# An adaLN block with routed experts on one Trainium2 core: in each expert block the tokens become the stationary operand and the middle is turned on TensorE

## The chip, the cores and the metric

One NeuronCore of a Trainium2 chip runs the whole program, in float32 throughout. The metric is device time in microseconds (us) of one execution. Five engines work side by side, each through its own instruction stream in order, and they meet at semaphores: TensorE (PE; its weight loads are listed apart as PEld), VectorE (DVE), ScalarE (ACT), GpSimd (POOL) and SyncE (SP), which here only issues DMAs.

## The reference, cut to what matters

The first half (a layer norm, a linear attention with a convolution, a gate) isn't touched. The second half is a layer norm followed by a mixture of experts on 4 x 1024 = 4096 tokens of width 256. Each token goes to 6 of 32 experts, and there is a shared expert that all tokens pass.

```python
# x: 4096 tokens x 256; E = 32 experts, I = 128, TOP_K = 6
routing_weights = softmax(x @ router_weight.T)
_, top_idx = top_k(routing_weights + e_score_bias, TOP_K)
top_w = take_along_axis(routing_weights, top_idx); top_w = top_w / top_w.sum(...)
combine = zeros((T, E)).at[arange(T)[:, None], top_idx].add(top_w)
gu = einsum('th,eih->tei', x, gate_up_proj)      # 256 -> 2 * 128 for an expert
gate, up = split(gu, 2, axis=-1)
hmid = silu(gate) * up                           # the "middle", 128 wide
y = einsum('tei,ehi->teh', hmid, down_proj)      # 128 -> 256
out = einsum('teh,te->th', y, combine) + shared_out
```

## The kernel before, in words

The kernel routes each token into rows of its experts in device memory (`expert_rows`), sorted by expert, and then works through BLOCKS = 224 blocks of 128 rows, each block with one expert. All 32 experts' weights stay in SBUF in `wall` (per expert 512 columns of gate and up, for two halves c of the 256 input features, and 256 columns of down). A table that is made on the chip gives each block's expert and first row, so every engine that needs an expert's number loads it into a register first (`expert_of`, line 362, a TENSOR_LOAD).

One block j passes these stations:

- SP loads its 128 rows into a ring of BUF = 8 buffers `xb` (line 441), once `weigh` of block j - 8 is done. GpSimd also scatters rows of the last batch among the first 96 blocks (line 512).
- `turn_block(j)`, PE: two 128x128 transposes of the rows into `ps_narrow[j % 2]` (line 1293).
- `copy_block(j)`, ACT: both into SBUF, `xbt` (line 851).
- `copy_weights(j)`, ACT: the expert's 512 gate and up columns from `wall` to `wgu`, four buffers, three blocks ahead (line 863).
- `gate_up(j)`, PE: four matmuls (line 1304). The stationary operand is a 128x128 piece of the weights, the moving one the 128 tokens. The gate then lies in columns 0 to 127 and up in columns 128 to 255 of `ps_wide[0][j % 2]`, features on the partitions.
- `silu(j)`, ACT (line 857), and `middle(j)`, DVE, which multiplies by up (line 1793) into `hmid[j % 2]`, features on the partitions, as `down` wants it for its stationary operand.
- `down(j)`, PE: one matmul (line 1312), `hmid` stationary, the 256 columns of the down weights moving, into `ps_wide[1][j % 2]`.
- `weigh(j)`, DVE: the row numbers of the outputs are copied to `dest` (line 1801), then the result is multiplied by each row's routing weight into `yb` (line 1803). GpSimd puts it out with an indirect DMA (line 609).

The order on each engine is written out by hand in `steps`, one step for each block. PE: `turn_block(j + 1)`, `gate_up(j)`, `down(j - 1)`. ACT: `copy_block(j + 1)`, `copy_weights(j + 3)`, `silu(j)`. DVE: `middle(j)`, `weigh(j - 1)`. A group is UNROLL = 16 steps. Groups 0 to 6 and 13 are written out, groups 7 to 12 are a loop on the chip (`Fori`), on every engine. In groups 3 to 6 there is also a "unit" of the shared expert: 16 passes of PE after step 6 (line 1327), 8 passes after step 10 (line 1336), an operation on DVE after step 8 (line 1809) and two after step 12 (lines 1818 and 1819). Small steps that make the second half of the table (lines 1744 to 1784 on DVE) stand between the first groups.

Each float32 matmul shows in the trace as two passes (two LDWEIGHTS and two MATMUL records), each transpose as one. After the last block the outputs of the 6 experts of each token are loaded back and summed (lines 1384, 1863 to 1872).

Of the kernel before, what the change touches and what calls it, by code (L numbers as in the profile page):

```python
# [10 lines left out]
ALU = mybir.AluOpType  # L11
# [4 lines left out]
P = 128  # L16
B, S, D = 4, 1024, 256
H, DK = 8, 32
HW = DK // 2
C = D // P  # L20
# [13 lines left out]
DOWN = C * 2 * I  # L34
# [41 lines left out]
def adaln_block_kernel(nc, x, w_q, w_k, w_v, w_g, w_o, lepe_w, lepe_b, w_router, e_bias, w_experts,  # L76
                       w_sg, w_su, w_sd, c_t, w_mod, rope_dim, consts, rank_consts, out):
    ctx = ExitStack()
    with ctx:
# [6 lines left out]
        def sem(name):  # L86
            return ctx.enter_context(nc.semaphore(name))
# [107 lines left out]
        wgu = take(4, DOWN, overlay=h2_at)  # L195
# [128 lines left out]
        s_wgu = sem("s_block_weights_copied")  # L324
        s_y, s_yc = sem("s_down"), sem("s_down_weighted")
        s_dest = sem("s_dest")
# [39 lines left out]
        def _(sp):  # L366
# [116 lines left out]
            with sp.Fori(HALFWAY + 1 + BUF, ROUNDS - 1) as g:  # L483
                load_blocks(g, False)
# [21 lines left out]
        def _(pool):  # L506
# [98 lines left out]
            for j in range(BLOCKS):  # L605
                u = j % UNROLL
                pool.wait_ge(s_dest, j + 1)
                pool.wait_ge(s_yc, j + 1)
                nc.gpsimd.indirect_dma_start(outs, bass.IndirectOffsetOnAxis(ap=dest[:, u:u + 1], axis=0),  # L609
                                             yb[u], None, bounds_check=last_out,  # L610
                                             oob_is_err=False).then_inc(s_put[u], 16)
                n = AHEAD + j // EVERY
                if j % EVERY == EVERY - 1 and n < TILES * TOPK:
                    scatter_row(B - 1, n)

        @block.scalar
        def _(act):
# [235 lines left out]
            def silu(j, u, early):  # L853
                act.wait_ge(s_gu, j + 1)
                if not early:
                    act.wait_ge(s_hm, j - 1)
# [13 lines left out]
            def steps(g, first, last, with_unit=False):  # L870
                for u in range(UNROLL):
                    j = g * UNROLL + u
                    if not (last and u == UNROLL - 1):
                        copy_block(j + 1, u + 1, first and u == 0)
                    if not (last and u >= UNROLL - 3):
                        copy_weights(j + 3, u + 3, first and u == 0)
                    silu(j, u, first and u < 2)
                    if u == 7 and with_unit:
                        unit_silu(g - FIRST_UNIT)
# [3 lines left out]
            copy_block(0, 0, True)  # L883
            act.wait_ge(s_wall, 16 * E)
            act.wait_ge(s_sd, BEFORE)
            for j in range(3):
                copy_weights(j, j, True)
            steps(0, True, False)
            for g in range(1, G // 2):
                steps(g, False, False, g >= FIRST_UNIT)  # L890
            with act.Fori(G // 2, G - 1) as g:
                steps(g, False, False)
            steps(G - 1, False, True)
# [14 lines left out]
        def _(pe):  # L908
# [375 lines left out]
            def turn_block(j, n, u, early, ends):  # L1284
                if ends:
                    pe.wait_ge(s_xb_end[u], 16)
                else:
                    pe.wait_ge(s_xb[u], (n + 1) * 16)
                if not early:
                    pe.wait_ge(s_xbc, j - 1)  # L1290
                rows_in = xb_end if ends else xb
                for c in range(C):
                    last = nc.tensor.transpose(ps_narrow[:, u % 2, c * P:(c + 1) * P], rows_in[:, u, c * P:(c + 1) * P], ident)  # L1293
                last.then_inc(s_xbt, 1)

            def gate_up(j, u, early):
                pe.wait_ge(s_xbc, j + 1)
                pe.wait_ge(s_wgu, j + 1)
                if not early:
                    pe.wait_ge(s_hm, j - 1)  # L1300
                for half in range(2):
                    for c in range(C):
                        first = c * 2 * I + half * I
                        last = mm(ps_wide[:, 0, u % 2, half * P:(half + 1) * P], wgu[:, u % 4, first:first + I],  # L1304
                                  xbt[:, u % 2, c * P:(c + 1) * P], start=(c == 0), stop=(c == C - 1))
                last.then_inc(s_gu, 1)

            def down(j, e, u, early):
                pe.wait_ge(s_hm, j + 1)
                if not early:  # L1310
# [29 lines left out]
            def steps(g, first, last, with_unit=False):  # L1340
                for u in range(UNROLL):
                    j = g * UNROLL + u
                    if not (last and u == UNROLL - 1):
                        turn_block(j + 1, g * LAPS + (u + 1) // BUF, (u + 1) % BUF, first and u == 0,
                                   last and u + 1 >= UNROLL - BUF)
# [11 lines left out]
            turn_block(0, 0, 0, True, False)  # L1357
# [3 lines left out]
            steps(0, True, False)  # L1361
            pe.wait_ge(s_sx, BEFORE)
            count(1, ps_kv)
            for g in range(1, G // 2):
                steps(g, False, False, g >= FIRST_UNIT)
# [4 lines left out]
            with pe.Fori(G // 2, G - 1) as g:  # L1370
                steps(g, False, False)
            steps(G - 1, False, True)
            down(BLOCKS - 1, expert_of(PE, BLOCKS - 1), (BLOCKS - 1) % 2, False)


# [29 lines left out]
        def _(dve):  # L1405
# [382 lines left out]
            def middle(j, u, early):  # L1788

                dve.wait_ge(s_hs, j + 1)  # L1790
                if not early:
                    dve.wait_ge(s_y, j - 1)
                v.tensor_tensor(hmid[:, u % 2, :], hsil[:, u % 2, :], ps_wide[:, 0, u % 2, P:2 * P], ALU.mult).then_inc(s_hm, 1)  # L1793

            def weigh(j, e, n, u, ends):

                rows_in = xb_end if ends else xb

                if not (isinstance(n, int) and n == 0):
                    dve.wait_ge(s_put[u], n * 16)  # L1800
                v.tensor_copy(dest[:, u:u + 1], rows_in[:, u % BUF, bass.ds(e + D + E, 1)]).then_inc(s_dest, 1)  # L1801
# [19 lines left out]
            def steps(g, first, last, with_unit=False):  # L1821
                expert = {}
                if not first:
                    expert[-1] = expert_of(DVE, g * UNROLL - 1)
# [12 lines left out]
                return expert  # L1837
# [6 lines left out]
            steps(0, True, False)  # L1844
            count_blocks(1, ps_kv)
            for g in range(1, G // 2):
                steps(g, False, False, g >= FIRST_UNIT)
# [5 lines left out]
            with dve.Fori(G // 2, G - 1) as g:  # L1853
                steps(g, False, False)
            expert = steps(G - 1, False, True)
            weigh(BLOCKS - 1, expert[UNROLL - 1], G - 1, UNROLL - 1, True)
# [94 lines left out]
```

## Time and profile before

| | us |
|---|---|
| median of 3 runs (lowest, highest) | 809.26 (809.04, 810.2) |
| the profiled execution's own time | 808.89 |
| its span, first to last instruction | 807.1 |
| expert blocks, first `gate_up` to last `down` | 369.0 to about 739 |
| PE busy / DVE / ACT / POOL | 739.7 / 485.6 / 447.9 / 411.2 |

The profile is of one execution. A line of a timeline or of the chain begins with the start in us from the first instruction, then the duration in us; where lines are merged, x2 or x8 is the number of records. PE's matmuls overlap: a record of 0.38 us may begin 0.22 us after the one ahead of it. So the step of the pipeline is read from starts, not from durations. The granted clock is TensorE's, as a share of 2.4 GHz.

### The profile page before, as it was taken

The numbers are of one execution on the slowest core, as the hardware profiler recorded it, in microseconds if no ns is written. First come the engines' busy times: TensorE is split into PE (matmuls) and PEld (weight loads), VectorE is DVE, ScalarE is ACT, GpSimd is POOL, SyncE is SP. The second block draws the span as 40 slices with busy tenths as digits, with TensorE's granted clock in tenths as the row PEclk, the third lists the DMA queues.
The fourth block names the chain that finished last, engine by engine and source line by source line (L and its number), as shares of the span: only waits on it lengthen the run. The fifth ranks groups of instructions, "written<-read, shape, count | busy, mean of one in ns | idle before, by whom it ended". The sixth has DMA issues, their size and how long they took to land.

```text
span 807.1 us, 16747 instructions
## 1 busy us (share of the span) xinstructions
PE 739.7 (92%) x4326; PEld 583.7 (72%) x4327; DVE 485.6 (60%) x1330; ACT 447.9 (56%) x1170; POOL 411.2 (51%) x420
## 2 busy tenths in 40 slices
PE   4996999999999999919999999999999999999992
PEld 4664657657666656508999999999999999997551
DVE  3656589879988862814554444444444444446698
ACT  5276564675556345205777665665777777773000
POOL 0000000057777777777777777774666666655000
PEclk9999799999999999969999999999999999999998
DMA  9400001024234798636778876675675666668994
GB/s 334 147 0 1 1 0 53 1 105 168 114 124 174 241 376 332 226 146 222 211 241 262 277 240 223 227 242 177 196 247 174 193 213 199 183 209 330 389 415 186
DMA packets 82598, 157.34 MB, mean 195 GB/s; under 512 B 14427, under 2 KB 55520, under 8 KB 82401
## 3 DMA queue, kind: packets, MB, share of 16 engines
q1 hardware_dynamic: 58336, 95.68, 37.0%
q0 software_dynamic: 19968, 56.67, 17.7%
q10 hardware_dynamic: 4224, 4.19, 1.5%
q8 instruction: 29, 0.48, 0.3%
q14 instruction: 41, 0.33, 0.2%
HBM read 87.10 MB, written 73.56 MB: 199 GB/s over the span
## 4 chain that ended last, share of the span: by engine, by line
PE 74%; DVE 10%; POOL 8%; issue 3%; ACT 3%; DMA 1%; SPq 0%; ACTq 0%; DVEq 0%; POOLq 0%
PE ps_wide L1304 25%; PE ps_wide L1312 12%; PE ps_wide L1072 8%; POOL expert_rows L512 8%; PE ps_narrow L1293 6%; PE ps_wide L1065 2%; DVE arena L1863 2%; PE ps_kv L1327 2%; PE ps_wide L947 2%; PE ps_wide L1094 2%; PE ps_narrow L1023 1%; PE ps_narrow L1085 1%; PE ps_kv L1094 1%; PE ps_wide L1080 1%; PE ps_wide L1243 1%
## 5 line engine op out<-in xcount | busy, mean ns | idle before, releaser
L512 POOL DMA_INDIRECT expert_rows<-arena,slot_i x192 | 193.2, 1006 | 224.9 <-DVE arena L1611 159.8
L609 POOL DMA_INDIRECT expert_outs<-arena,dest x224 | 217.8, 972 | 105.4 <-issue 66.5
L1304 PE MATMUL ps_wide<-arena 128*128 128x128 f32 x1792 | 237.0, 275 | 1.3 <-ACT arena L863 1.3
L1304 PEld LDWEIGHTS ps_wide<-arena 128*128 128x128 f32 x1792 | 217.8, 192 | 1.7 <-issue 1.5
L1793 DVE TENSOR_TENSOR arena<-arena,ps_wide 128x128 f32<-128x128 f32 x224 | 64.5, 288 | 188.6 <-ACT arena L857 126.1
L863 ACT COPY arena<-arena 128x512 f32 x224 | 138.4, 619 | 33.7 <-issue 12.6
L851 ACT COPY arena<-ps_narrow 128x256 f32<-128x256 f32 x224 | 83.3, 372 | 101.4 <-PE ps_narrow L1293 99.6
L1312 PE MATMUL ps_wide<-arena 128*128 x448 | 134.3, 382 | 0.4 <-DVE arena L1793 0.4
L1803 DVE TENSOR_SCALAR arena<-ps_wide,arena 128x256 f32<-128x256 f32 x224 | 107.3, 479 | 1.1 <-issue 0.6
L1293 PE MATMUL ps_narrow<-cst,arena 128*128 128x128 f32 x448 | 86.1, 274 | 16.9 <-DMA arena<-expert_rows 16.9
L1293 PEld LDWEIGHTS ps_narrow<-cst,arena 128*128 128x128 f32 x448 | 62.7, 141 | 40.3 <-DMA arena<-expert_rows 18.2
L1072 PE MATMUL ps_wide<-arena 128*128 128x512 f32 x168 | 76.8, 605 | 2.8 <-DVE arena L1506 2.8
L1312 PEld LDWEIGHTS ps_wide<-arena 128*128 128x128 f32 x448 | 68.0, 192 | 1.2 <-issue 1.0
L857 ACT ACTIVATE arena<-ps_wide 128x128 f32<-128x128 f32 x224 | 60.6, 270 | 2.1 <-PE ps_wide L1304 2.1
L1072 PEld LDWEIGHTS ps_wide<-arena 128*128 128x128 f32 x168 | 32.0, 194 | 39.5 <-issue 39.0
L1617 DVE SCALAR_TENSOR_TENSOR arena<-arena 128x1024 f32<-128x1024 f32 x32 | 39.6, 1278 | 0.2
L669 ACT ACTIVATE arena<-x,arena 128x256 f32<-128x256 f32 x56 | 28.3, 594 | 9.7 <-DVE arena L1429 9.7
L1801 DVE CAST dest<-arena 128x1 uint32 x224 | 32.9, 147 | 0.2 <-issue 0.2
L947 PE MATMUL ps_wide<-arena 128*128 128x512 f32 x72 | 32.9, 596 | 0.0
L1529 DVE TENSOR_TENSOR arena<-ps_wide,arena 128x1024 f32<-128x1024 f32 x8 | 9.8, 1225 | 33.1 <-PE ps_wide L1072 30.8
L1065 PE MATMUL ps_wide<-arena 128*128 128x256 f32 x128 | 28.9, 379 | 0.0
L1065 PEld LDWEIGHTS ps_wide<-arena 128*128 128x128 f32 x128 | 24.1, 190 | 5.3 <-issue 2.4
(237 smaller groups left out, 962.2 us busy)
## 6 DMA issues: line engine op xcount, KB each, us to landing
arena<-expert_rows SPq DMA_DIRECT2D x224, 160.0 KB, 2.7
arena<-expert_outs SPq DMA_DIRECT2D x48, 512.0 KB, 12.1
arena<-w_experts SPq DMA_DIRECT2D x32, 384.0 KB, 8.9
expert_rows<-pad_row SPq DMA_DIRECT2D x33, 160.0 KB, 1.8
out<-x ACTq DMA_DIRECT2D x8, 512.0 KB, 10.0
expert_outs<-arena,dest POOLq DMA_INDIRECT x224
x<-x SPq DMA_DIRECT2D x3, 1024.0 KB, 10.9
h_cols<-arena SPq DMA_DIRECT2D x6, 512.0 KB, 3.4
```

What stands on the lines that cost most here:

```text
L512: nc.gpsimd.indirect_dma_start(rows, bass.IndirectOffsetOnAxis(ap=slots_i[b % 2][:, t, k:k + 1], axis=0), hrows[b % 2][:, t, :], None, bou ...
L609: nc.gpsimd.indirect_dma_start(outs, bass.IndirectOffsetOnAxis(ap=dest[:, u:u + 1], axis=0), yb[u], None, bounds_check=last_out, oob_is_er ...
L851: nc.scalar.copy(xbt[:, u % 2, :], ps_narrow[:, u % 2, 0:C * P]).then_inc(s_xbc, 1)
L857: nc.scalar.activation(hsil[:, u % 2, :], ps_wide[:, 0, u % 2, 0:P], ACT.Silu).then_inc(s_hs, 1)
L863: nc.scalar.copy(wgu[:, u % 4:u % 4 + 1, :], wall[:, bass.ds(e, 1), 0:DOWN]).then_inc(s_wgu, 1)
L1065: last = mm(ps_wide[:, slot, i // 2, (i % 2) * D:(i % 2 + 1) * D], lhs[:, c, first:first + P], w[:, c, :], start=(c == 0), stop=(c == C - 1))
L1072: last = mm(ps_wide[:, slot, m], w[:, c, m * P:(m + 1) * P], rhs[:, c, hf * HALF:(hf + 1) * HALF], start=(c == 0), stop=(c == C - 1))
L1293: last = nc.tensor.transpose(ps_narrow[:, u % 2, c * P:(c + 1) * P], rows_in[:, u, c * P:(c + 1) * P], ident)
L1304: last = mm(ps_wide[:, 0, u % 2, half * P:(half + 1) * P], wgu[:, u % 4, first:first + I], xbt[:, u % 2, c * P:(c + 1) * P], start=(c == 0 ...
L1312: mm(ps_wide[:, 1, u % 2, 0:D], hmid[:, u % 2, :], wall[:, bass.ds(e, 1), DOWN:DOWN + D], start=True, stop=True).then_inc(s_y, 1)
L1793: v.tensor_tensor(hmid[:, u % 2, :], hsil[:, u % 2, :], ps_wide[:, 0, u % 2, P:2 * P], ALU.mult).then_inc(s_hm, 1)
L1803: v.tensor_scalar(yb[u], ps_wide[:, 1, u % 2, 0:D], rows_in[:, u % BUF, bass.ds(e + D, 1)], None, ALU.mult).then_inc(s_yc, 1)
```

## The change

- In `gate_up` the operands trade places: a block's turned tokens (`xbt`, 128x128 for each c) are stationary, and the expert's weights pass as the moving operand, 256 columns at once (gate and up together), straight from `wall`. There are two matmuls in the place of four, and `copy_weights` with `wgu` is gone.
- The result, and so `hmid`, now has tokens on the partitions. So PE transposes it (`turn_mid`, into columns 256 to 383 of the bank that `down` writes), and ACT copies it to SBUF (`copy_mid` into `hmid_t`). `down` uses `hmid_t`.
- The hand order has one more stage. PE: `turn_block(j + 1)`, `gate_up(j)`, `turn_mid(j - 1)`, `down(j - 2)`. ACT: `copy_block(j + 1)`, `silu(j)`, `copy_mid(j - 1)`. DVE: `weigh(j - 2)`, `middle(j)`, so the two have also changed their order within a step.
- Waits that other waits imply are dropped, among them `s_xbc` ahead of `turn_block`, `s_hm` and `s_wgu` ahead of `gate_up`, `s_yc` ahead of `down`, `s_y` ahead of `middle`, `s_dest` on GpSimd.
- The loops on the chip are written out.
- PE loads the block's expert number ahead of `gate_up` now, since `gate_up` reads `wall` at that number.

```diff
-            def copy_block(j, u, early):
+            def copy_block(j, u):
                 act.wait_ge(s_xbt, j + 1)
-                if not early:
-
-                    act.wait_ge(s_gu, j - 1)
...
-            def copy_weights(j, u, early):
-                e = expert_of(ACTE, j)
-                if not early:
-                    act.wait_ge(s_gu, j - 3)
-                nc.scalar.copy(wgu[:, u % 4:u % 4 + 1, :], wall[:, bass.ds(e, 1), 0:DOWN]).then_inc(s_wgu, 1)
+            def copy_mid(j):
+                act.wait_ge(s_hmt, j + 1)
+                nc.scalar.copy(hmid_t[:, j % 2, :], ps_wide[:, 1, j % 2, D:D + P]).then_inc(s_hmc, 1)
...
-            def gate_up(j, u, early):
+            def gate_up(j, e):
                 pe.wait_ge(s_xbc, j + 1)
-                pe.wait_ge(s_wgu, j + 1)
-                if not early:
-                    pe.wait_ge(s_hm, j - 1)
-                for half in range(2):
-                    for c in range(C):
-                        first = c * 2 * I + half * I
-                        last = mm(ps_wide[:, 0, u % 2, half * P:(half + 1) * P], wgu[:, u % 4, first:first + I],
-                                  xbt[:, u % 2, c * P:(c + 1) * P], start=(c == 0), stop=(c == C - 1))
+                for c in range(C):
+                    last = mm(ps_wide[:, 0, j % 2, 0:2 * I], xbt[:, j % 2, c * P:(c + 1) * P],
+                              wall[:, bass.ds(e, 1), c * 2 * I:(c + 1) * 2 * I], start=(c == 0), stop=(c == C - 1))
                 last.then_inc(s_gu, 1)
 
-            def down(j, e, u, early):
+            def turn_mid(j):
                 pe.wait_ge(s_hm, j + 1)
-                if not early:
-                    pe.wait_ge(s_yc, j - 1)
-                mm(ps_wide[:, 1, u % 2, 0:D], hmid[:, u % 2, :], wall[:, bass.ds(e, 1), DOWN:DOWN + D],
+                nc.tensor.transpose(ps_wide[:, 1, j % 2, D:D + P], hmid[:, j % 2, :], ident).then_inc(s_hmt, 1)
+
+            def down(j, e):
+                pe.wait_ge(s_hmc, j + 1)
+                mm(ps_wide[:, 1, j % 2, 0:D], hmid_t[:, j % 2, :], wall[:, bass.ds(e, 1), DOWN:DOWN + D],
                    start=True, stop=True).then_inc(s_y, 1)
...
-                    gate_up(j, u, first and u < 2)
-                    if u or not first:
-                        down(j - 1, expert_of(PE, j - 1), (u - 1) % 2, first and u < 3)
+                    expert[j] = expert_of(PE, j)
+                    gate_up(j, expert[j])
+                    if j:
+                        turn_mid(j - 1)
+                    if j > 1:
+                        down(j - 2, expert.pop(j - 2))
...
-                    expert[u] = expert_of(DVE, j)
-                    middle(j, u, first and u < 2)
-                    if u:
-                        weigh(j - 1, expert[u - 1], g, u - 1, last and u - 1 >= UNROLL - BUF)
-                    elif not first:
-                        weigh(j - 1, expert[-1], g - 1, UNROLL - 1, False)
+                    expert[j] = expert_of(DVE, j)
+                    if j > 1:
+                        weigh(j - 2, expert.pop(j - 2), last and u - 2 >= UNROLL - BUF)
+                    middle(j, u)
```

One step on PE before, late in group 6. The names in brackets are the semaphores that an instruction waits for; ISA is an instruction of PE's sequencer (a wait, or the arithmetic of an address), TENSOR_LOAD the load of the expert's number.

```order
L1293 MATMUL ps_narrow<-cst,arena 128x128 [waits s_block_copied,s_block_in5]
L1293 MATMUL ps_narrow<-cst,arena 128x128
L1304 MATMUL ps_wide<-arena 128x128 [waits s_mid,s_block_weights_copied,s_block_copied]
L1304 MATMUL ps_wide<-arena 128x128 x3
L362 TENSOR_LOAD table
L1312 ISA [waits s_down_weighted,s_mid]
L1312 MATMUL ps_wide<-arena 128x256
```

The same step after the change; the line numbers are those of the changed kernel (1280 is `turn_block`, 1286 `gate_up`, 1292 `turn_mid`, 1296 `down`).

```order
L1280 MATMUL ps_narrow<-cst,arena 128x128 [waits s_block_in6]
L1280 MATMUL ps_narrow<-cst,arena 128x128
L361 TENSOR_LOAD table
L1286 ISA [waits s_block_copied]
L1286 MATMUL ps_wide<-arena 128x256
L1286 ISA
L1286 MATMUL ps_wide<-arena 128x256
L1292 MATMUL ps_wide<-cst,arena 128x128 [waits s_mid]
L1296 ISA [waits s_mid_copied]
L1296 MATMUL ps_wide<-arena 128x256
```

Four matmuls of 128 moving columns have become two of 256, a transpose that waits for the middle stands between them and `down`, and the load of the expert's number has moved ahead of `gate_up`.

DVE in two steps of group 6 before: the middle stands ahead of the weighing of the block before it.

```order
L1793 TENSOR_TENSOR arena<-arena,ps_wide 128x128 [waits s_down,s_silu]
L1801 ISA [waits s_outputs_put12]
L1801 COPY dest<-arena 128x1
L1803 ISA [waits s_down]
L1803 TENSOR_SCALAR arena<-ps_wide,arena 128x256
L362 TENSOR_LOAD table
```

The same engine there after the change (1790 and 1792 are `weigh`, 1781 is `middle`).

```order
L361 TENSOR_LOAD table
L1790 ISA [waits s_outputs_put13]
L1790 COPY dest<-arena 128x1
L1792 ISA [waits s_down]
L1792 TENSOR_SCALAR arena<-ps_wide,arena 128x256
L1781 TENSOR_TENSOR arena<-arena,ps_wide 128x128 [waits s_silu]
```

The weighing of block j - 2, with its wait for `down(j - 2)`, has moved ahead of the middle of block j.

## Rows read from the trace of the kernel before

**Rows 1.** The page: the span, and busy time of each engine.

```profile
span 807.1 us, 16747 instructions
PE 739.7 (92%) x4326; PEld 583.7 (72%) x4327; DVE 485.6 (60%) x1330; ACT 447.9 (56%) x1170; POOL 411.2 (51%) x420
```

**Rows 2.** The chain that ended last, over two blocks: start, duration, what ran.

```profile
501.78 0.22 PE ps_narrow L1293 x2
502.00 0.89 PE ps_wide L1304 x8
502.89 0.43 PE ps_wide L1312 x2
503.32 0.22 PE ps_narrow L1293 x2
```

**Rows 3.** Busy time of 96 blocks (groups 7 to 12): engines in order, clock, DMA share, GB/s.

```profile
core 0: us, PE busy (x) PEld busy (x) DVE busy (x) ACT busy (x) POOL busy (x), PEclk, DMA share, GB/s
566.00:714.00 148.00, 147.96 (x1149) 138.07 (x1148) 72.23 (x288) 111.45 (x288) 92.86 (x96) 1.00 0.65 196
```

**Rows 4.** The chain elsewhere: 16 passes of 256 columns, 12 passes of 512 columns.

```profile
455.86 3.45 PE ps_kv L1327 x16
34.71 5.15 PE ps_wide L1072 x12
```

**Rows 5.** Instructions of lines 1290, 1300 and 1311 (PE's sequencer): count, min/median/max ns.

```profile
L1290 PEldq EVENT_SEMAPHORE  x216: 51/51/51, 369.0 to 734.0; - x108
L1300 PEldq EVENT_SEMAPHORE  x216: 51/51/51, 371.5 to 735.5; - x108
L1311 PEldq EVENT_SEMAPHORE  x216: 51/51/51, 373.2 to 737.4; - x108
```

**Rows 6.** The timeline of a block's step: start, duration, engine, instruction.

```profile
600.89 0.37 ACT L851 COPY arena<-ps_narrow 128x256 f32<-128x256 f32 x1 [0.48 <-PE ps_narrow L1293]
600.41 0.44 PE L1293 MATMUL ps_narrow<-cst,arena 128*128 128x128 f32 x2
601.58 0.60 PE L1312 MATMUL ps_wide<-arena 128*128 x2
```

**Rows 7.** The timeline of the last block, after which PE and DVE wait for each other.

```profile
738.34 0.69 PE L1312 MATMUL ps_wide<-arena 128*128 x2 [0.35 <-DVE arena L1793]
739.19 0.48 DVE L1803 TENSOR_SCALAR arena<-ps_wide,arena 128x256 f32<-128x256 f32 x1 [0.48 <-PE ps_wide L1312]
```

**Rows 8.** DVE's timeline in two steps with work of the shared expert.

```profile
462.79 0.48 DVE L1803 TENSOR_SCALAR arena<-ps_wide,arena 128x256 f32<-128x256 f32 x1
463.18 0.68 DVE L1809 TENSOR_TENSOR arena<-arena,ps_kv 128x512 f32<-128x512 f32 x1
470.93 0.69 DVE L1818 TENSOR_TENSOR ps_kv<-ps_kv,mod_row 128x512 f32<-128x512 f32 x1
471.65 0.69 DVE L1819 TENSOR_TENSOR x<-x,ps_kv 128x512 f32<-128x512 f32 x1
472.26 0.28 DVE L1793 TENSOR_TENSOR arena<-arena,ps_wide 128x128 f32<-128x128 f32 x1
472.45 0.14 DVE L1801 CAST dest<-arena 128x1 uint32 x1
472.52 0.47 DVE L1803 TENSOR_SCALAR arena<-ps_wide,arena 128x256 f32<-128x256 f32 x1
```

**Rows 9.** The timeline of the first blocks.

```profile
368.81 1.22 DVE L1496 TENSOR_TENSOR x<-x,ps_kv 128x1024 f32<-128x1024 f32 x1
369.00 1.13 PE L1304 MATMUL ps_wide<-arena 128*128 128x128 f32 x8 [1.28 <-ACT arena L863]
371.33 0.69 PE L1312 MATMUL ps_wide<-arena 128*128 x2
```

**Rows 10.** The page's DMA issues: KB each, us to landing; and what line 1293 waited for.

```profile
arena<-expert_rows SPq DMA_DIRECT2D x224, 160.0 KB, 2.7
  DMA arena<-expert_rows: 35.1, 3
```

**Rows 11.** Instructions of line 362, PE's load of an expert's number: min/median/max ns.

```profile
L362 PEldq TENSOR_LOAD <-table x224: 296/305/900, 370.2 to 737.0; - x112
```

More of the change, by code:

```diff
@@ L194, in adaln_block_kernel @@
         rden_x = take(TILES, P, overlay=h2_at + TILES * D // 2, rows_=TILES * H)
-        wgu = take(4, DOWN, overlay=h2_at)
+        hmid_t = take(2, P, overlay=h2_at)
         hrow_at = at[0]
@@ L482, in _ @@
                     load_h2(LAST[g - HALFWAY - 1])
-            with sp.Fori(HALFWAY + 1 + BUF, ROUNDS - 1) as g:
+            for g in range(HALFWAY + 1 + BUF, ROUNDS - 1):
                 load_blocks(g, False)
@@ L843, in _, with silu @@
                 shared_silu(i)
[L846 removed]
+            def copy_block(j, u):
                 act.wait_ge(s_xbt, j + 1)
[L848 to L850 removed]
                 nc.scalar.copy(xbt[:, u % 2, :], ps_narrow[:, u % 2, 0:C * P]).then_inc(s_xbc, 1)
[L853 removed]
+            def silu(j, u):
                 act.wait_ge(s_gu, j + 1)
[L855 to L856 removed]
                 nc.scalar.activation(hsil[:, u % 2, :], ps_wide[:, 0, u % 2, 0:P], ACT.Silu).then_inc(s_hs, 1)
[L859 to L863 removed]
+            def copy_mid(j):
+                act.wait_ge(s_hmt, j + 1)
+                nc.scalar.copy(hmid_t[:, j % 2, :], ps_wide[:, 1, j % 2, D:D + P]).then_inc(s_hmc, 1)
             def unit_silu(n):
@@ L868, in unit_silu, with steps @@
                 nc.scalar.activation(unit_mid, ps_kv[:, 0].rearrange("p (c n) -> p c n", c=C), ACT.Silu).then_inc(s_us, 1)
-            def steps(g, first, last, with_unit=False):
+            def steps(g, last, with_unit=False):
                 for u in range(UNROLL):
@@ L873, in steps @@
                     if not (last and u == UNROLL - 1):
[L874 to L877, printed above, removed]
+                        copy_block(j + 1, u + 1)
+                    silu(j, u)
+                    if j:
+                        copy_mid(j - 1)
                     if u == 7 and with_unit:
@@ L882, in _ @@
             act.wait_ge(s_slot, B + 1)
[L883 to L888, printed above, removed]
-            for g in range(1, G // 2):
[L890 to L893, printed above, removed]
+            copy_block(0, 0)
+            steps(0, False)
+            for g in range(1, G // 2):
+                steps(g, False, g >= FIRST_UNIT)
+            for g in range(G // 2, G - 1):
+                steps(g, False)
+            steps(G - 1, True)
+            copy_mid(BLOCKS - 1)
             def put_out(n):
@@ L1280, in _, with turn_block @@
             rounds(pe, body)
-            def turn_block(j, n, u, early, ends):
+            def turn_block(n, u, ends):
                 if ends:
@@ L1338, in unit_down, with steps @@
                 last.then_inc(s_ud, 1)
-            def steps(g, first, last, with_unit=False):
+            expert = {}
+            def steps(g, last, with_unit=False):
                 for u in range(UNROLL):
@@ L1343, in steps @@
                     if not (last and u == UNROLL - 1):
-                        turn_block(j + 1, g * LAPS + (u + 1) // BUF, (u + 1) % BUF, first and u == 0,
-                                   last and u + 1 >= UNROLL - BUF)
-                    gate_up(j, u, first and u < 2)
-                    if u or not first:
-                        down(j - 1, expert_of(PE, j - 1), (u - 1) % 2, first and u < 3)
+                        turn_block(g * LAPS + (u + 1) // BUF, (u + 1) % BUF, last and u + 1 >= UNROLL - BUF)
+                    expert[j] = expert_of(PE, j)
+                    gate_up(j, expert[j])
+                    if j:
+                        turn_mid(j - 1)
+                    if j > 1:
+                        down(j - 2, expert.pop(j - 2))
                     if u == 6 and with_unit:
@@ L1356, in _ @@
             shared_up(3)
-            turn_block(0, 0, 0, True, False)
+            turn_block(0, 0, False)
             shared_down(3)
@@ L1360, in _ @@
             G = BLOCKS // UNROLL
-            steps(0, True, False)
+            steps(0, False)
             pe.wait_ge(s_sx, BEFORE)
@@ L1364, in _ @@
             for g in range(1, G // 2):
-                steps(g, False, False, g >= FIRST_UNIT)
+                steps(g, False, g >= FIRST_UNIT)
                 if g == 1:
@@ L1369, in _ @@
                     find(1, ps_kv)
[L1370 to L1373, printed above, removed]
+            for g in range(G // 2, G - 1):
+                steps(g, False)
+            steps(G - 1, True)
+            turn_mid(BLOCKS - 1)
+            down(BLOCKS - 2, expert[BLOCKS - 2])
+            down(BLOCKS - 1, expert[BLOCKS - 1])
             def sum_planes(n):
@@ L1786, in _, with middle, weigh @@
             rounds(dve, body)
-            def middle(j, u, early):
+            def middle(j, u):
                 dve.wait_ge(s_hs, j + 1)
[L1791 to L1795, printed above, removed]
+                v.tensor_tensor(hmid[:, u % 2, :], hsil[:, u % 2, :], ps_wide[:, 0, u % 2, I:2 * I], ALU.mult).then_inc(s_hm, 1)
+            def weigh(j, e, ends):
                 rows_in = xb_end if ends else xb
-                if not (isinstance(n, int) and n == 0):
+                n, u = j // UNROLL, j % UNROLL
+                if n:
                     dve.wait_ge(s_put[u], n * 16)
-                v.tensor_copy(dest[:, u:u + 1], rows_in[:, u % BUF, bass.ds(e + D + E, 1)]).then_inc(s_dest, 1)
+                v.tensor_copy(dest[:, u:u + 1], rows_in[:, u % BUF, bass.ds(e + D + E, 1)])
                 dve.wait_ge(s_y, j + 1)
@@ L1819, in unit_add, with steps @@
                 v.tensor_tensor(part, part, by_tile, ALU.add).then_inc(s_ux, 1)
[L1821 to L1824, printed above, removed]
+            expert = {}
+            def steps(g, last, with_unit=False):
                 for u in range(UNROLL):
                     j = g * UNROLL + u
-                    expert[u] = expert_of(DVE, j)
-                    middle(j, u, first and u < 2)
-                    if u:
-                        weigh(j - 1, expert[u - 1], g, u - 1, last and u - 1 >= UNROLL - BUF)
-                    elif not first:
-                        weigh(j - 1, expert[-1], g - 1, UNROLL - 1, False)
+                    expert[j] = expert_of(DVE, j)
+                    if j > 1:
+                        weigh(j - 2, expert.pop(j - 2), last and u - 2 >= UNROLL - BUF)
+                    middle(j, u)
                     if u == 8 and with_unit:
@@ L1836, in steps @@
                         unit_add(g - FIRST_UNIT)
-                return expert
             G = BLOCKS // UNROLL
@@ L1843, in _ @@
             shared_add(3)
-            steps(0, True, False)
+            steps(0, False)
             count_blocks(1, ps_kv)
             for g in range(1, G // 2):
-                steps(g, False, False, g >= FIRST_UNIT)
+                steps(g, False, g >= FIRST_UNIT)
                 if g == 1:
@@ L1852, in _ @@
             dve.wait_ge(s_table, 3)
[L1853 to L1856, printed above, removed]
+            for g in range(G // 2, G - 1):
+                steps(g, False)
+            steps(G - 1, True)
+            weigh(BLOCKS - 2, expert[BLOCKS - 2], True)
+            weigh(BLOCKS - 1, expert[BLOCKS - 1], True)
             def add_planes(n):
```

7 lines of the change are left out of this document (1 added, 6 removed).

## The prediction, written before the changed kernel ran

> **What bounds the kernel now.** The table of engines comes first: PE is busy 92% of the span [rows 1]. A busy PE can still hide waits, so the chain that ended last comes next. In the expert blocks it holds nothing but PE: two transposes, eight passes of `gate_up`, two of `down`, and the next block's transposes begin at once [rows 2]. From transpose to transpose that is 503.32 - 501.78 = 1.54 us, and 96 blocks take 148.00 us with PE busy for 147.96 of them at the full clock [rows 3]: 1.542 us each. I take 1.545 as the step before, 224 of them.
>
> Now what fills the step. Eight passes of 128 columns take 0.89 us, 0.111 each; two passes of 256 take 0.43, 0.216 each; a transpose takes 0.11 [rows 2]. Elsewhere 16 passes of 256 take 3.45 us (0.216 each), and 12 passes of 512 take 5.15 (0.429 each) [rows 4]. The price of a pass doubles with its columns and has almost no fixed part. So PE is held by the columns that stream through it, not by how many weights are loaded or how many instructions there are. 0.89 + 0.43 + 0.22 = 1.54: no gap is left.
>
> **The change part by part.**
>
> *Weights 256 wide.* Eight passes of 128 columns become four of 256: 4 x 0.216 = 0.86 in place of 0.89 us. The columns are the same, 1024, so only 0.03 us is gained.
>
> *The middle turned on PE.* One more pass of 128 columns, 0.11 us, as `turn_block`'s are [rows 2]. The streaming step becomes 0.22 + 0.86 + 0.11 + 0.43 = 1.62 us. PE has no idle time to hide it, so 0.08 x 224 = 18 us is the least that the change should cost.
>
> *The copy of weights dropped.* ACT is busy for 111.45 of 148 us [rows 3], so it was not the bound; it gains room that nobody waits for. The new `copy_mid` is half as wide as `copy_block`, which takes 0.37 us [rows 6], and it has almost a step's time before `down` needs it. Nothing for either.
>
> *The implied waits dropped.* Three instructions of PE's sequencer go, of 51 ns each [rows 5]. The matmuls ahead of them fill the time without a gap [rows 2], so the sequencer runs ahead and they are hidden. Nothing.
>
> *The loops written out.* 96 blocks inside the loop took 1.542 us each [rows 3], those written out ahead of it 1.54 [rows 2]. Nothing.
>
> *The new order on DVE.* This term makes the forecast. `middle(j)` now stands behind `weigh(j - 2)`, and that waits for `down(j - 2)`, the last work of step j on PE. What is queued behind the waiting instruction is the very `middle(j)` for which PE's `turn_mid(j)` waits in step j + 1, and the next `down` stands behind that. This closes a ring that goes round once in a step. From `down(j - 2)`'s first pass:
> - both passes of `down` to their end: 0.60 us [rows 6];
> - the end of `down` to the start of the weighing: the last block's ended at 738.34 + 0.69 = 739.03, the weighing began at 739.19 [rows 7]: 0.16;
> - the start of the weighing to the start of what follows on DVE: 463.18 - 462.79 = 0.39 [rows 8];
> - the middle: 0.29 (0.28 in [rows 8]);
> - the signal to the next engine: transposes that ended at 600.85 released the copy at 600.89 [rows 6]: 0.04;
> - a weight load that had to wait, ahead of its pass: the pair of `down` that waited took 0.69 where the others take 0.60 [rows 6, 7]: 0.09;
> - the pass of `turn_mid`, 0.11, and then the next `down` begins.
>
> The sum is 1.68 us. It is more than the 1.62 that PE streams, so the ring, not the streaming, sets the step, and PE shows a hole of 0.06 us ahead of each `turn_mid`. `silu(j)` isn't in the ring: `gate_up(j)` ends ahead of `down(j - 2)`. The blocks cost (1.68 - 1.545) x 224 = 30.2 us.
>
> *Smaller terms.* After `middle(12)` of a unit's group DVE adds the shared part. In the ring's time the middle starts at 0.60 + 0.16 + 0.39 = 1.15; then 0.19 to the next operation, 472.26 - 470.93 = 1.33 for the two additions and 0.07 for `dest` [rows 8] make 2.74, where the next weighing is due at 1.68 + 0.76 = 2.44. That is 0.3 late, 4 times: 1.2 us. The one multiplication of a unit fits. The table's small operations between groups are of the same kind: 0.4 in all. The 8 pieces of unit work on PE let the ring catch up, 8 x 0.06 = -0.5. At the start PE waited 1.28 us for the copied weights, and `down(0)` began at 371.33 [rows 9]. Now DVE is free at 368.81 + 1.22 = 370.03, and after a middle of 0.29 `turn_mid(0)` can begin at 370.4: about -1. At the end the last block has a transpose and a copy more on its way: a single transpose (0.44 for the pair less one step of 0.11: 0.33), the copy at under 0.37, and signals [rows 6]: 0.7.
>
> *The rows' lead.* Load j waits for `weigh(j - 8)`, which now comes a step later. Before, it was done 0.8 us into the step after its `down`, five steps ahead of `turn_block(j)` at 1.54: a lead of some 6.9 us; now four steps of 1.68, some 5.9. A load lands 2.7 us after issue, and blocks waited for one three times in all, nearly all of that before the first block [rows 10]. Two to three us of margin stay. Nothing.
>
> **A rule against the row.** Rows 4 say that a pass costs by its columns. The Trainium skill ("TensorE: Matmul & The Clock Gate", Back-to-back issue gap) has both: a table of the single gap by which 256 columns cost nearly twice 128, and the statement that in a real stream of loads and matmuls the load counts too, with a spacing of 81 ns at 128 columns and 131 ns at 512. By that second rule wide passes would be cheap and the change would help PE; what it would give here is the third rival. The trace sides with the table (0.111, 0.216, 0.429), for float32 passes.
>
> **The rivals.**
> - *Streaming only* (14%). The ring closes faster than I add up, since two of its pieces, 0.16 and 0.09, rest on a single place where PE and DVE waited for each other. If it is under 1.62, PE's columns set the step: 808.9 + 18 + 1 = 828 us. For it: I am only 0.06 above. Against: each piece is a distance between starts or ends that the trace shows.
> - *PE's sequencer becomes the bound* (13%). The load of the expert's number (0.305 us, up to 0.90) [rows 11] and the address of `wall` now stand ahead of `gate_up` and behind a wait for `copy_mid`. If they are not through in time, each step has a second hole. At 0.1 us it costs 22 us more: about 862, at half that 851. Against: after `copy_mid` of block j - 1, about 0.5 us behind `down(j - 2)`, the sequencer needs 0.1 + 0.31 + 0.06 us and has until `gate_up` of the next step but one, over a us later.
> - *The pass is priced by its load* (3%). If the 12 passes of a step cost 1.545 / 12 = 0.13 each whatever their width, nine cost 1.16, and the ring rules: 1.68 with its three passes of 0.216, 0.11 and the overlap at 0.13 is about 1.62. Even so: 826. Rows 4 speak against it.
> - *Faster: the waits were on PE's path* (4%). Three waits of 51 ns [rows 5] may pace PE where I see only matmuls. Dropped, they give 0.153 us a step; with streaming at +0.08 the step falls to 1.47: 808.9 - 0.075 x 224 = 792. It decides the sign once more than 0.08 of the 0.153 lies on the path, and the ring would have to be under 1.545 as well. Against: the passes add up to the step without a gap [rows 2].
> - *No difference* (2%). The ring is loose, and the streaming cost is given back by waits dropped on all engines.
>
> **How the numbers follow.** The profiled execution took 808.89 us, with a span of 807.1; the median of the runs is 809.26, 0.4 above. 808.9 + 30.2 + 1.2 + 0.4 - 0.5 - 1.0 + 0.7 = 839.9; I say 840. The forecast itself, with a ring between 1.65 and 1.72 us, has 64% and spans 834 to 849. The range takes in the streaming case at 828 and the load case at 826 and, above, the nearer half of the sequencer's: 825 to 852, with some 87% before I allow for what I don't see. A measurement of this kernel can tell a change of about 0.2% from none. Slower by more: 0.64 + 0.14 + 0.13 + 0.03 = 0.94; the same 0.02; faster 0.04.
>
> **What would show it.** The step from `gate_up` to `gate_up` should read 1.68 us. A `gate_up` pass should read 0.216 us. PE's idle time should stand ahead of `turn_mid` (line 1292) with DVE's middle (line 1781) as its releaser, 0.06 us times 224, and DVE's middle should start 0.39 us after the weighing, not at the end of `silu`. If PE's chain is without a hole at 1.62, the ring was loose. If PE's holes stand ahead of `gate_up`, or are released by ACT or by the sequencer, the order on DVE isn't the cause. A pass at 0.13 us would break the whole sum.

## The result

The changed kernel takes 838.42 us (median of 9 runs, 836.85 to 844.73) where the kernel before takes 808.68 (10 runs): a ratio of 1.037, with a 95% interval of 1.034 to 1.039. It is 30 us slower. 840 was forecast.

| us, from the two profiled executions | before | after |
|---|---|---|
| the execution's own time | 808.89 | 837.85 |
| span | 807.1 | 836.0 |
| first `gate_up` begins | 369.0 | 365.5 |
| from there to the start of the last `gate_up` | 367.5 | 398.4 |
| from the last `gate_up`'s start to the end | 70.6 | 72.2 |
| one step (median of 223, `gate_up` to `gate_up`) | 1.546 | 1.674 |

All of the loss lies in the expert blocks: 223 steps x (1.674 - 1.546) = 28.5 us of the 29.0 by which the spans differ (836.05 and 807.06). The rest nearly cancels: 2.4 more in single steps that are longer than the others, 3.5 less before the blocks, 1.6 more behind them.

### The profile page after: what moved, and what is told of

Read it like the earlier page. It is cut to its first block, busy times and chain, and to the rows that moved or that the text cites. A ratio compares the mean times of both kernels' runs of the same rounds, so it can differ in the third digit from the quotient of the medians.

```text
span 836.0 us, 13210 instructions
## 1 busy us (share of the span) xinstructions
PE 770.6 (92%) x3654; PEld 557.4 (67%) x3654; DVE 485.6 (58%) x1329; ACT 369.3 (44%) x1169; POOL 411.4 (49%) x420
## 4 chain that ended last, share of the span: by engine, by line
PE 72%; DVE 11%; POOL 8%; issue 3%; ACT 2%; DMA 2%; SPq 1%; DVEq 0%; POOLq 0%
PE ps_wide L1286 22%; PE ps_wide L1296 12%; PE ps_wide L1061 8%; POOL expert_rows L511 8%; PE ps_narrow L1280 6%; PE ps_wide L1292 3%; PE ps_wide L1054 2%; DVE arena L1849 2%; PE ps_kv L1311 2%; PE ps_wide L936 2%; PE ps_wide L1083 1%; PE ps_narrow L1012 1%; PE ps_narrow L1074 1%; PE ps_kv L1083 1%; DMA arena<-w_g 1%
## 5 line engine op out<-in xcount | busy, mean ns | idle before, releaser
L1286 PE MATMUL ps_wide<-arena 128*128 x896 | 232.2, 382 | 0.3 <-issue 0.2
L1286 PEld LDWEIGHTS ps_wide<-arena 128*128 128x128 f32 x896 | 152.7, 190 | 13.8 <-issue 1.2
L1296 PE MATMUL ps_wide<-arena 128*128 x448 | 139.1, 392 | 0.0
L1296 PEld LDWEIGHTS ps_wide<-arena 128*128 128x128 f32 x448 | 66.8, 188 | 1.5 <-issue 0.4
L1292 PE MATMUL ps_wide<-cst,arena 128*128 128x128 f32 x224 | 65.0, 290 | 2.2 <-DVE arena L1781 1.9
L1781 DVE TENSOR_TENSOR arena<-arena,ps_wide 128x128 f32<-128x128 f32 x224 | 62.0, 277 | 0.0
L1292 PEld LDWEIGHTS ps_wide<-cst,arena 128*128 128x128 f32 x224 | 31.1, 139 | 44.8 <-DVE arena L1781 42.9
L854 ACT COPY arena<-ps_wide 128x128 f32<-128x128 f32 x224 | 58.1, 260 | 3.1 <-PE ps_wide L1292 3.0
L1061 PEld LDWEIGHTS ps_wide<-arena 128*128 128x128 f32 x168 | 31.7, 192 | 38.9 <-issue 38.4
```

Of the source, the lines that this page charges most:

```text
L854: nc.scalar.copy(hmid_t[:, j % 2, :], ps_wide[:, 1, j % 2, D:D + P]).then_inc(s_hmc, 1)
L1061: last = mm(ps_wide[:, slot, m], w[:, c, m * P:(m + 1) * P], rhs[:, c, hf * HALF:(hf + 1) * HALF], start=(c == 0), stop=(c == C - 1))
L1286: last = mm(ps_wide[:, 0, j % 2, 0:2 * I], xbt[:, j % 2, c * P:(c + 1) * P], wall[:, bass.ds(e, 1), c * 2 * I:(c + 1) * 2 * I], start=(c = ...
L1292: nc.tensor.transpose(ps_wide[:, 1, j % 2, D:D + P], hmid[:, j % 2, :], ident).then_inc(s_hmt, 1)
L1296: mm(ps_wide[:, 1, j % 2, 0:D], hmid_t[:, j % 2, :], wall[:, bass.ds(e, 1), DOWN:DOWN + D], start=True, stop=True).then_inc(s_y, 1)
```

## The profile after

The page's first rows; they answer to [rows 1].

```profile
span 836.0 us, 13210 instructions
PE 770.6 (92%) x3654; PEld 557.4 (67%) x3654; DVE 485.6 (58%) x1329; ACT 369.3 (44%) x1169; POOL 411.4 (49%) x420
```

PE has fewer passes (3654 for 4326) and fewer loads, ACT has lost its copies (448 to 369 us of work), and PE is as busy as before, 92%. The page alone would not tell what went wrong. The chain that ended last does, over a step at 640 us (line 1280 is `turn_block`, 1286 `gate_up`, 1292 `turn_mid`, 1296 `down`); it answers to [rows 2].

```profile
641.83 0.22 PE ps_narrow L1280 x2
642.05 0.86 PE ps_wide L1286 x4
642.91 0.13 PE ps_wide L1292
643.04 0.46 PE ps_wide L1296 x2
643.50 0.22 PE ps_narrow L1280 x2
```

643.50 - 641.83 = 1.67 us. The four wide passes take 0.86 in place of 0.89. The turned middle takes 0.13, not 0.11, and `down` 0.46, not 0.43: this is where the step is longer than its columns. Who is waited for stands in the instructions of line 1292 (this is the part on idle time) and in DVE's timeline.

```profile
  DVE arena L1781: 44.8, 198
```

```profile
640.31 0.48 DVE L1792 TENSOR_SCALAR arena<-ps_wide,arena 128x256 f32<-128x256 f32 x1 [0.93 <-PE ps_wide L1296]
640.71 0.28 DVE L1781 TENSOR_TENSOR arena<-arena,ps_wide 128x128 f32<-128x128 f32 x1
640.90 0.15 DVE L1790 CAST dest<-arena 128x1 uint32 x1
641.98 0.48 DVE L1792 TENSOR_SCALAR arena<-ps_wide,arena 128x256 f32<-128x256 f32 x1 [0.93 <-PE ps_wide L1296]
```

In 198 of 224 steps the weight load of `turn_mid` waited for the middle (line 1781). The middle itself starts right behind the weighing, 640.71 - 640.31 = 0.40 us, with no idle time of its own; the weighing has sat idle 0.93 us for `down` (line 1296). DVE idles for more than half of the step, and still sets it, because its idle time stands at the wrong place: in front of a wait for the very engine that waits for what comes next.

## The experiments

Times of whole runs scatter by 5 us and more on this kernel (last section), so where a step's length is at issue it is read from the trace, as the median distance from one `gate_up` to the next. In blocks 112 to 223 over nine in ten steps of each trace lie within 0.003 us of that median; ahead of them, beside the shared expert's units, half or more do. Steps well off it are called single steps here. The chains are shown over a step near 640 us. Where a time is given in ns or to 0.001 us, it is from the trace's single records.

**1. The middle put first, from block 112 on.** In this order `turn_mid(j)` may write while `weigh(j - 2)` still reads, and both used the same bank. So the turned middle moves to `ps_kv`, free by then. (A wait for the weighing also stands ahead of the very last `down`.)

```diff
-                    if j > 1:
-                        weigh(j - 2, ...)
-                    middle(j, u)
+                    if j >= FULL:
+                        middle(j, u)
+                    if j > 1:
+                        weigh(j - 2, ...)
+                    if j < FULL:
+                        middle(j, u)
...
+        def turned_mid(j):
+            return ps_kv[:, j % 2, 0:P] if j >= FULL else ps_wide[:, 1, j % 2, D:D + P]
```

> The changed kernel, but from block 112 on DVE does the middle of block j ahead of the weighing of block j - 2, as it stood ahead before the change. So that the two may overlap, the turned middle of these blocks lies in the two banks of ps_kv, which are free there. Ring theory (the step of 1.674 us is set by weighing, middle, turn, down, one behind the other): blocks 0 to 111 keep 1.674 us, blocks 112 to 223 fall to what PE streams, 1.625 us, and PE's wait for the middle ahead of the turn is gone there; the run is 112 x 0.049 = 5.5 us shorter than the changed kernel, 832 to 833. Sequencer rival (PE's load of the expert's number and the addresses hold the step): the late blocks stay at 1.67 and the run at 838. If only the columns mattered: 838 as well.

Blocks 0 to 111 took 1.674 us a step, blocks 112 to 223 took 1.628. The run: 834.5 us (832.5 to 840.7), ratio 1.030 (1.025 to 1.035), where 832 to 833 was expected. The chain in a late step (1284 `turn_block`, 1290 `gate_up`, 1296 `turn_mid`, 1300 `down`):

```profile
640.50 0.22 PE ps_narrow L1284 x2
640.72 0.86 PE ps_wide L1290 x4
641.58 0.11 PE ps_kv L1296
641.69 0.44 PE ps_wide L1300 x2
642.13 0.22 PE ps_narrow L1284 x2
```

0.22 + 0.86 + 0.11 + 0.43 or 0.44: PE's passes and nothing between them. DVE's middle (line 1786) is now released by the silu on ACT and not queued behind the weighing (line 1797):

```profile
640.30 0.29 DVE L1786 TENSOR_TENSOR arena<-arena,ps_wide 128x128 f32<-128x128 f32 x1 [0.80 <-ACT arena L854]
640.65 0.48 DVE L1797 TENSOR_SCALAR arena<-ps_wide,arena 128x256 f32<-128x256 f32 x1
```

The ring held the step, and it is worth 0.046 us of the 0.128. The other 0.082 are left when it is open.

**2. The control: the other bank alone.** Experiment 1 without its change of order.

> A control for the middle put first: the changed kernel in its own order, but from block 112 on the turned middle lies in the banks of ps_kv, as it did there. Ring theory: the step stays at 1.674 us in all blocks, the run at 838. Rival that the bank which the turned middle shared with down held the step: the late blocks fall to 1.628 by the bank alone.

1.674 us in the early blocks and 1.673 to 1.674 in the late ones; 837.8 us, 838 expected, ratio 1.035 (1.032 to 1.038). It was the order, not the bank.

**3. The ring made longer.**

```diff
+                    for n in range(2):
+                        v.tensor_copy(spare_u[:, ...], ident[:, 0:1])
                     middle(j, u)
```

> The changed kernel with two more one-column copies on DVE in each step, between the weighing and the middle; they go to spare columns. Each holds DVE for about 0.064 us before the next operation starts. Ring theory: every one lengthens the ring in full, so the step grows by 0.13 us to 1.80, and the run by 224 x 0.13 = 29 us to about 867. Rival that PE's columns or its sequencer set the step: DVE sits idle for over a third of the step, the copies are hidden, and the run stays at 838.

The step is 1.794 us, 0.120 more for two copies of 0.06 each, on an engine that idles for most of the step. 866.0 us, ratio 1.067 (1.062 to 1.072); 867 was expected. In the chain the wait shows as a longer piece of `turn_mid` (line 1293), 0.25 where the columns are 0.11; the four wide passes are as before:

```profile
640.51 0.22 PE ps_narrow L1281 x2
640.73 0.86 PE ps_wide L1287 x4
641.60 0.25 PE ps_wide L1293
641.84 0.46 PE ps_wide L1297 x2
```

What DVE does between the weighing and the middle is paid in full. With experiment 1 the ring is shown from both sides.

**4. The turn of the middle left out.**

```diff
+                if j > 1:
+                    pe.wait_ge(s_hm, j - 1)
...
-                    if j:
-                        turn_mid(j - 1)
...
-                mm(ps_wide[:, 1, j % 2, 0:D], hmid_t[:, j % 2, :], wall[...
+                mm(ps_wide[:, 1, j % 2, 0:D], hmid[:, j % 2, :], wall[...
```

> The changed kernel without the transpose of the middle and without its copy: down takes the untransposed middle, so that part of the computation is left out and the output isn't the reference's. A wait for the middle of block j - 2 stands ahead of gate_up(j). Theory: the ring is gone, PE streams 0.217 + 0.866 + 0.433 = 1.516 us a step, 0.158 less than the changed kernel and 0.029 less than the kernel before; the run takes 838 - 35 = 803 us, some 6 us less than before. So weights that pass 256 wide would gain 3% of a step and no more. Rival that a pass is priced by its weight load or by a fixed cost: eight passes are gone or merged of twelve, and the step falls well under 1.5 us, towards 1.0 to 1.2, the run under 770.

The step is 1.516 us, as expected, in every group:

```profile
640.54 0.22 PE ps_narrow L1277 x2
640.75 0.86 PE ps_wide L1285 x4
641.62 0.43 PE ps_wide L1295 x2
642.05 0.22 PE ps_narrow L1277 x2
```

So the wide passes are worth 0.030 us a step against the kernel before, and a pass isn't priced by its load. The run missed its expectation: 811.2 us and a ratio of 0.999 (0.996 to 1.002), not 803. In the profiled execution (814.1) two things took it. It began its blocks at 372.4 us, 7 us later than the changed kernel's, for a reason ahead of the blocks (last section). And single steps were long, by some 10 us in sum where the kernel before had 2.

Of these 10 us a part was spent in waits for a block's rows, six of some length and three short ones. The longest, 1.8 us ahead of the weight load of `turn_block`, was for one load:

```profile
603.17 3.30 DMA arena<-expert_rows
606.47 0.04 issue
606.52 0.44 PE ps_narrow L1277 x2
606.95 0.19 issue
```

Another part, 17 waits of `gate_up`'s weight load, by which PE lost 4.4 us, the profile puts down to nothing ("issue", as in the last line). The records show PE's sequencer there. In all 17 the weight load began 0.049 us after its address was ready, and in no block of this trace is that distance shorter. In nine of them the sequencer had just been released from a wait for rows at `turn_block`, and it began to load the expert's number only then, 0.56 us and more ahead of `gate_up`. In four of the other eight that load itself took 0.38 to 0.75 us, where the median is 0.30. So at this pace the sequencer costs time in single steps, though not in the common one.

**5. The added pass by itself, in the kernel before.**

```diff
+                nc.tensor.transpose(ps_narrow[:, u % 2, C * P:(C + 1) * P], rows_in[:, u, 0:P], ident)
                 for c in range(C):
```

> The kernel before with a third transpose of 128 columns in each turn_block, into unused columns of the same bank; nothing reads it. It prices the added pass alone, with no wait. Theory (PE's columns fill the step): the step grows from 1.545 by 0.109 to 1.654 us, the run by 24 us to 833. Rival that a pass can hide beside others on PE, or that waits hold part of the step: the run grows by less than half of that, under 821.

The step is 1.655 us, 0.109 more. 831.9 us where 833 was expected, ratio 1.025 (1.021 to 1.028): 20 us against the runs of before beside it, 24 by the steps. PE has no room for a pass.

```profile
641.55 0.11 PE ps_narrow L1292
641.66 0.22 PE ps_narrow L1294 x2
641.88 0.89 PE ps_wide L1305 x8
642.77 0.43 PE ps_wide L1313 x2
643.20 0.11 PE ps_narrow L1292
```

**6. The waits and the loops by themselves, in the kernel before.**

```diff
-                if not early:
-                    pe.wait_ge(s_xbc, j - 1)
...
-            with pe.Fori(G // 2, G - 1) as g:
+            for g in range(G // 2, G - 1):
```

(and the same for the other waits and the loops of ACT, DVE and SP)

> The kernel before with the implied waits dropped on PE, ACT, DVE and GpSimd and the loops on the chip written out, and nothing else. Theory: PE streams columns without a gap in either form, so the step stays at 1.546 us and the run within 0.2% of the kernel before. Rival that the waits lie on PE's path: three of 51 ns a step are gone, the step falls to about 1.40 and the run to 775; if a third of that lies on the path, 797. Rival that code fetched for the written-out blocks costs: above the kernel before by over 0.2%.

The step is 1.546 us in every group, that of the kernel before to the last digit. 806.4 us (12 runs), ratio 0.998 (0.996 to 1.000). The waits aren't on PE's path. Whether this form is 1 or 2 us better than the kernel before isn't settled: the interval ends at no difference. Its ratio is the lowest of the versions tried.

**7. The expert's number loaded a step earlier.**

```diff
-                    expert[j] = expert_of(PE, j)
                     gate_up(j, expert[j])
+                    if j + 1 < BLOCKS:
+                        expert[j + 1] = expert_of(PE, j + 1)
```

> The changed kernel, but PE loads the expert's number of block j + 1 behind gate_up(j), a step ahead of its use. Ring theory: nothing in the ring is touched, the step stays at 1.674 us, the run at 838. In the changed kernel's trace the address for gate_up stood ready only some 0.04 to 0.15 us ahead of its weight load, so the sequencer is nearly as late as the ring; the rival that it sets the step would give up to 0.05 us a step back: 1.625, and a run of 827.

The common step is 1.673 us, so the load isn't on its path. The run took 842.7 us where 838 was expected, ratio 1.040 (1.035 to 1.044); the profiled execution began its blocks at 372.2 us, 6.7 later than the changed kernel's.

In the blocks themselves the edit did help, in single steps: from the first `gate_up` to the last they took 396.3 us in place of 398.4. In the changed kernel the weight load of 26 of the 224 `gate_up`s began 0.049 us after its address, as early as it ever does; in this one none did, and the nearest had 0.12. Most of the 26 stand behind a load of the expert's number that took 0.5 us or more, once 0.82:

```profile
L361 PEldq TENSOR_LOAD <-table x224: 295/305/822, 361.2 to 763.4; - x112
```

So the sequencer rival is refuted for the step and true on a small scale: about 2 us of the run.

**8. Both: the middle first, and the number earlier.**

> The kernel of the middle put first from block 112 on, and also the expert's number loaded a step ahead. That kernel's late blocks took 1.627 us. Theory: these are PE's columns alone (0.217 + 0.866 + 0.109 + 0.433 = 1.625), so nothing changes: 1.627 us, a run of 832 to 834. Rival that with the ring open the sequencer is the next limit: the late blocks fall below 1.627.

The late blocks took 1.628 us, as in experiment 1. So the sequencer isn't the next limit of the common step behind the ring; PE's passes are. The run took 836.6 us where 832 to 834 was expected, ratio 1.033 (1.029 to 1.037). In the profiled execution three steps near block 128 were long, by 4.0 us together, and the chain shows why:

```profile
598.67 5.62 DMA arena<-expert_rows
604.29 0.04 issue
604.34 0.44 PE ps_narrow L1284 x2
604.78 1.47 PE ps_wide L1290 x4
```

One load of rows took 5.6 us, and PE idled for 2.1. Then its passes were slow: four of 256 columns took 1.47 us in place of 0.87. The granted clock was 0.58 from 604.3 to 608.0, where it is 1.00 ahead of the wait: for most of that stretch TensorE ran at the lower of its two levels. Without these three steps, and without the same three of experiment 1, the blocks took 1.9 us less than there: again the sequencer's share.

## Why the prediction was right

The sum closes with the experiments to 0.003 us: 1.546 - 0.030 + 0.109 = 1.625, and 1.628 was measured. All numbers are one step in us:

| term | forecast | measured | from |
|---|---|---|---|
| weights 256 wide | -0.03 | -0.030 | 4 against before |
| the middle's turn | +0.11 | +0.109 | 5 against before |
| streaming step | 1.62 | 1.628 | 1, late blocks |
| the ring on top | +0.06 | +0.046 | after against 1 |
| waits, loops | 0 | 0.000 | 6 against before |
| step | 1.68 | 1.674 | after |

- *What bounds the kernel.* That the price of a pass goes by its columns alone was read from [rows 2] and [rows 4]. It held wherever it was tried, and it carried the sign: from 1792 to 1920 columns a step, on an engine without a gap.
- *The ring.* Its pieces, as medians over the regular steps of the changed trace, in ns: both passes of `down` 624 (forecast 600), to the weighing 150 (160), weighing to middle 401 (390), middle 277 (290), to the waiting weight load 53 (40), from there to the next `down` 167 (90 + 110 = 200). The sum is 1672, the step 1674. The shape of the ring and its four middle pieces are right to 13 ns. The first piece was 24 too short and the last 33 too long, and that these cancel is luck. The forecast had taken both passes of `down` at their streaming pace and put the excess of a waiting load ahead of `turn_mid`; in the trace 28 ns of it stand inside `down`, and the pass of `turn_mid` begins 40 ns behind its load, not 90. With these two pieces right and the others as forecast, the sum would have been 1.67.
- *The rival with streaming only* fell by experiments 1 and 2, the one with the load's price by 4, the one with the waits on PE's path by 6, and the one with the sequencer, as far as the common step goes, by 7.
- *A wrong reason for a right number.* I said that PE's sequencer would have more than 1 us to spare ahead of `gate_up`. In the changed trace the address for `gate_up` was ready 0.05 to 0.21 us before its weight load in the regular steps (median 0.20), and 0.05 is the least that it ever is; so the room was 0.16 us or less, and in 26 blocks there was none. What was wrong is the assumption that the sequencer runs ahead as far as its own waits allow. In the traces here it did not pass an instruction that still waited: in the ring's steps the address of `down`, whose own wait was long satisfied, was worked out at the moment at which `turn_mid`'s weight load was released (600.125 and 600.129 us), and the load of the next expert's number began behind that, at 600.254. `down`'s own weight load came 0.049 us behind its address, which is probably why the chain shows 0.46 for it; no run separates that. The term called nothing was nothing in the common step and some 2 us in the run (experiments 7 and 8).
- *The rows' lead* was called nothing, with two to three us of margin. In the changed kernel one wait for rows is left inside the blocks, 0.6 us. But the margin was reckoned with the median load: in experiment 8, where the lead is also four steps, one took 5.6 us, and at the shorter step of experiment 4 six were waited for.
- *Smaller terms.* A unit's two additions cost 0.31 us in three groups and 0.63 in the fourth (0.3, 4 times, was forecast), and the steps with a unit's passes gave the ring's excess back in the step behind them. The start was forecast at -1 and is -3.5. Of this the 1.28 us of waiting for copied weights [rows 9] are gone by the change; PE waited 0.61 for the first middle instead. The rest, some 2 us, lies ahead of the blocks, in work that the change doesn't touch. It was not forecast, and its cause isn't shown. The end was forecast at 0.7 and is 1.6: `turn_mid` of the last block waited 0.88 us for its middle, which stood in the ring a last time.

```profile
368.19 0.33 PE L1292 MATMUL ps_wide<-cst,arena 128*128 128x128 f32 x1 [0.61 <-DVE arena L1781]
766.60 0.33 PE L1292 MATMUL ps_wide<-cst,arena 128*128 128x128 f32 x1 [0.88 <-DVE arena L1781]
```

Of the 2.4 us in single steps about 2 went with the sequencer's late loads (experiment 7), in one execution of each. Why a load of an expert's number takes 0.3 us mostly and 0.5 to 0.8 at times isn't shown. That the written-out code is fetched late there isn't shown either; in experiment 6, with the loops written out in the kernel before, the blocks of groups 7 to 12 had no long step.

## What to carry to other kernels

Where TensorE's passes already stand back to back, count the columns that stream before and after. Here fewer matmuls and fewer weight loads brought 0.030 us of 1.546 and a relieved helper engine nothing, while a transpose cost as much as any pass of its width (0.109 us). When an order is written by hand, go round each ring of waits once and add it up: an engine that is idle for half of the step can set it, if it waits at the head of its queue with the work that the others need next behind it. If such a ring is only a few per cent over the streaming time, changing two lines on the idle engine opens it, but that gives back only what the ring took. And a wait that moves to the front of an engine's order also holds back the register loads and addresses behind it: look for their room too, not in the median alone but in the longest ones.

## What the runs showed of the hardware that was not expected

Runs of one kernel differ by some 5 us, and the difference arises ahead of the blocks. Of 17 runs of the kernel before in one group, eleven took 807.2 to 808.7 us and six 810.0 to 813.3. Of the ten profiled executions, seven began their blocks at 365.2 to 369.0 us, and three (experiments 4, 6 and 7) at 372.2 to 373.4. In those three the granted clock from 200 to 300 us was 0.91, in the seven 0.97 or 0.98. Here are two executions that run the same code there, the changed kernel's and that of experiment 7 (the engines' busy times, then the granted clock):

```profile
200.00:300.00 100.00, 93.52 (x426) 62.74 (x426) 82.16 (x209) 50.55 (x133) 75.35 (x75) 0.98 0.54 206
```

```profile
200.00:300.00 100.00, 93.89 (x412) 65.22 (x410) 80.32 (x200) 44.49 (x115) 71.06 (x70) 0.91 0.49 186
```

At a clock of 0.91 in place of 0.98 of 2.4 GHz, so with 17 us of the stretch at the lower level in place of 3.4, PE got through 412 passes in place of 426, and the first block began at 372.2 us in place of 365.5. What makes the clock fall in one execution and not in another isn't shown. For a change of less than 1% of this kernel the step in the trace is the better measure than the time of a run.
